# Layer 0 without the identity in its weights, and x loaded by halves of its features

### What does this kernel compute?

```python
w = weight[adapter_ids]                       # 64 of 16 matrices, 512 x 512
x = x + einsum('bsi,boi->bso', x, w)          # layer 0
base_out = einsum('bti,oi->bto', x, W) + b    # layer 1
lora_h = einsum('bti,bir->btr', x, lora_As[slots])
x = x + base_out + 2.0 * einsum('btr,bro->bto', lora_h, lora_Bs[slots])
```

### What does the change do?

The identity is no longer added to the weights of layer 0; VectorE adds a window's input while it takes the product from PSUM, both halves. x is loaded in units of 256 rows by 256 features: eight units of the first 256 features, then eight of the others. The first weights are loaded by halves of their input features, the second half behind the last units of x. Window 0 runs its products of the first features before the last four units are transposed, and the others after them. The integers (meta) are issued by ScalarE, and the constants are loaded in three parts. The diff, cut to its core:

```diff
+FHALF = D // 2
+UNITS = TILES
 PIECES = ((0, 2), (2, 2), (4, 2), (6, 2), (8, 2), (10, 2), (12, 2), (14, 1), (15, 1))
+PIECES_AHEAD_OF_W = 6
 TURN_BANKS = 5
+RAW_BY_ACT = tuple(range(UNITS // 2)) + (8, 10, 12, 14, 15)
 RAW_BY_DVE = (9, 11, 13, 15)
+FIRST = CAPS[0]
...
+        def x_from(k):
+            (u, n), (f, i) = PIECES[k], half_and_tile(PIECES[k][0])
+            return x[P * i:P * i + 2 * P * n, FHALF * f:FHALF * f + FHALF].rearrange("(t p) d -> p t d", p=P)
 
         def x_piece(k):
-            i, n = PIECES[k]
-            return w_raw[:, STAGE + i // C, i % C:i % C + n, :]
+            (u, n), (f, i) = PIECES[k], half_and_tile(PIECES[k][0])
+            return w_raw[:, STAGE + i // C, i % C:i % C + 2 * n, FHALF * f:FHALF * f + FHALF]
+
+        def first_half_of(r, row):
+            return xx[:, 0:2, (r + GAP) * T:(r + GAP) * T + T], x_all[:, 0:2, bass.ds(row, T)]
+
+        def rest_of(r, row):
+            c0 = 2 if r < FIRST else 0
+            return xx[:, c0:C, (r + GAP) * T:(r + GAP) * T + T], x_all[:, c0:C, bass.ds(row, T)]
...
-            sp.dma_start(mt[:, :], meta).then_inc(s_meta, 16)
-            for k, (i, n) in enumerate(PIECES):
-                sp.dma_start(x_piece(k), x[P * i:P * i + P * n, :].rearrange("(t p) d -> p t d", p=P)).then_inc(x_in[k], 16)
+            for k in range(PIECES_AHEAD_OF_W):
+                sp.dma_start(x_piece(k), x_from(k)).then_inc(x_in[k], 16)
...
-                    sp.dma_start(w_raw[:, 0, :, 0:2 * P], weights[bass.ds(a, 1), :, :, 0:2 * P]).then_inc(w_in[0], 16)
-                    sp.dma_start(w_raw[:, 0, :, 2 * P:D], weights[bass.ds(a, 1), :, :, 2 * P:D]).then_inc(w_first, 16)
+                    sp.dma_start(w_raw[:, 0, 0:2, :], weights[bass.ds(a, 1), :, 0:2, :]).then_inc(w_first, 16)
+                    for k in range(PIECES_AHEAD_OF_W, len(PIECES)):
+                        sp.dma_start(x_piece(k), x_from(k)).then_inc(x_in[k], 16)
+                    sp.dma_start(w_raw[:, 0, 2:C, :], weights[bass.ds(a, 1), :, 2:C, :]).then_inc(w_in[0], 16)
...
-            pool.wait_ge(s_cst, 16)
-            pool.wait_ge(w_in[0], 16)
-            add_identity(0, 0, 2)
-            pool.wait_ge(w_first, 16)
-            add_identity(0, 2, 2)
-            add_identity_to(1)
+            pool.wait_ge(s_cst, 32)
             pool.wait_ge(lora_rows_ready, 1)
             pool.wait_ge(rows_ready, 1)
             lora_b_in(0)
             lora_b_in(1)
-            add_identity_to(2)
+            add_identity_to_w1()
             for v in range(NA):
-                if v + 3 <= item(NA - 1):
-                    add_identity_to(v + 3)
...
-            act.dma_start(cst[:, :], consts).then_inc(s_cst, 16)
+            act.dma_start(mt[:, :], meta).then_inc(s_meta, 16)
+            act.dma_start(ident, consts[:, IDENT:IDENT + P]).then_inc(s_cst, 16)
+            act.dma_start(cst[:, 0:MASK], consts[:, 0:MASK]).then_inc(s_cst, 16)
...
-            def take_x1(v, to):
-                n = widest(v) * T
-                act.wait_ge(mm_half, 2 * v + 1)
-                act.activation(xx[:, 0:2, bass.ds(to, n)], banks(0)[:, :, 0:n], ACT.Copy).then_inc(x1_by_act, 1)
...
+            for u in RAW_BY_ACT[:UNITS // 2]:
+                raw_x(u)
+            act.dma_start(cst[:, MASK:IDENT], consts[:, MASK:IDENT]).then_inc(s_mask, 16)
+            act.wait_ge(table_ready, 1)
+            know_rows(0)
+            raw_ready(act, UNITS // 2)
+            for r in range(FIRST):
+                if r not in RANK_BY_DVE:
+                    first_rank(r, row[r])
+            for u in RAW_BY_ACT[UNITS // 2:]:
+                raw_x(u)
+                if u == 10:
                     know_rows(2 * RANKS_AT_ONCE)
-            raw_ready(act, TILES)
+            raw_ready(act, UNITS)
...
+            def turn_x(u):
+                f, i = half_and_tile(u)
+                pe.wait_ge(x_in[piece_of(u)], 16)
+                if f == 0 and u >= TURN_BANKS:
+                    raw_ready(pe, u - TURN_BANKS + 1)
+                if f == 1:
+                    raw_ready(pe, max(UNITS // 2, u - C + (2 if u in RAW_BY_ACT and u in RAW_BY_DVE else 1)))
+                for c in range(2):
+                    for t in range(2):
+                        mm = pe.transpose(turn_bank(u, c)[:, P * (2 * c + t):P * (2 * c + t) + P],
+                                          tile_in(i + t)[:, FHALF * f + P * c:FHALF * f + P * c + P], ident)
                 mm.then_inc(x_turned, 1)
...
-            for i in range(3, TILES):
-                turn_x(i)
-                if i % 2 == 1:
-                    keep_warm(1, P)
+            for u in range(3, UNITS // 2):
+                turn_x(u)
+            keep_warm(1)
+            pe.wait_ge(table_ready, 1)
+            pe.wait_ge(lora_rows_ready, 1)
+            pe.wait_ge(redo_ready, 1)
+            pe.wait_ge(pads_ready, 1)
+            at = load_values(pe, "from0_", T_FROM, 4, GAP * T, (GAP + B - 1) * T)
+            turn_x(8)
+            turn_x(9)
+            keep_warm(2, to=PA[:, 3, :])
+            turn_x(10)
+            turn_x(11)
+            keep_warm(1, to=PA[:, 3, :])
...
+            def block(v, at, ob, cs):
+                h, slot, n = ob // 2, item(v) % NW, widest(v) * T
+                for c in cs:
+                    mm = pe.matmul(banks(h)[:, ob % 2, 0:n], w_raw[:, slot, c, P * ob:P * ob + P],
+                                   xx[:, c, bass.ds(at, n)], start=(c == 0), stop=(c == C - 1))
+                if ob % 2 == 1 and C - 1 in cs:
+                    mm.then_inc(mm_half, 1)
+
+            def first_window(at):
+                pe.wait_ge(first_by_act, FIRST - up_to(FIRST, RANK_BY_DVE))
+                pe.wait_ge(first_by_dve, up_to(FIRST, RANK_BY_DVE))
+                pe.wait_ge(w_first, 16)
+                block(0, at, 0, (0, 1))
+                block(0, at, 1, (0, 1))
+                for u in range(12, UNITS):
+                    turn_x(u)
+                block(0, at, 2, (0, 1))
+                block(0, at, 3, (0, 1))
+                pe.wait_ge(ranks_by_act, FIRST - up_to(FIRST, RANK_BY_DVE))
+                pe.wait_ge(ranks_by_dve, up_to(FIRST, RANK_BY_DVE))
+                pe.wait_ge(w_in[0], 16)
+                for ob in range(C):
+                    block(0, at, ob, (2, 3))
+
             def window(v, at):
-                slot, n, need = item(v) % NW, widest(v) * T, ranks_for(v)
+                need = ranks_for(v)
                 pe.wait_ge(ranks_by_act, need - up_to(need, RANK_BY_DVE))
                 pe.wait_ge(ranks_by_dve, up_to(need, RANK_BY_DVE))
+                pe.wait_ge(w_in[item(v) % NW], 16 * (item(v) // NW) + 16)
                 for ob in range(C):
-                    h = ob // 2
                     if ob == 3 and v >= LAG - 1 and v % 2 == 1:
                         turn_a((v - LAG + 1) // 2)
                     if ob % 2 == 0:
-                        pe.wait_ge(w_diag, item(v) + 2 if v > 0 else h + 1)
-                        if v >= 1:
-                            pe.wait_ge((x1_by_act, x1_by_dve)[h], v)
-                    for c in range(C):
-                        mm = pe.matmul(banks(h)[:, ob % 2, 0:n], w_raw[:, slot, c, P * ob:P * ob + P],
-                                       xx[:, c, bass.ds(at, n)], start=(c == 0), stop=(c == C - 1))
-                    if ob % 2 == 1:
-                        mm.then_inc(mm_half, 1)
+                        pe.wait_ge(x1_ready, 2 * v + ob // 2 - 1)
+                    block(v, at, ob, range(C))
...
-            keep_warm(2)
-            pe.wait_ge(table_ready, 1)
-            pe.wait_ge(lora_rows_ready, 1)
-            pe.wait_ge(pads_ready, 1)
-            for v in range(NA):
+            first_window(at[0])
+            for v in range(1, NA):
...
-            def take_x1(v, to):
-                n = widest(v) * T
-                dve.wait_ge(mm_half, 2 * v + 2)
-                dve.tensor_copy(xx[:, 2:4, bass.ds(to, n)], banks(1)[:, :, 0:n]).then_inc(x1_by_dve, 1)
+                to, of = rest_of(r, row)
+                dve.tensor_copy(to, of).then_inc(ranks_by_dve, 1)
+
+            def take_x1(v, h, to, at):
+                n, obs = widest(v) * T, slice(2 * h, 2 * h + 2)
+                dve.wait_ge(mm_half, 2 * v + h + 1)
+                dve.tensor_tensor(xx[:, obs, bass.ds(to, n)], banks(h)[:, :, 0:n], xx[:, obs, bass.ds(at, n)], ALU.add)\
+                    .then_inc(x1_ready, 1)
...
+            know_rows(RANKS_AT_ONCE)
+            raw_ready(dve, UNITS // 2)
+            for r in RANK_BY_DVE:
+                if r < FIRST:
+                    first_rank(r, row[r])
+            for u in RAW_BY_DVE:
+                raw_x(u)
+                if u == 11:
+                    know_rows(3 * RANKS_AT_ONCE)
+            raw_ready(dve, UNITS)
...
+                take_x1(v, 0, to[v % 4], at[v % 4])
                 if v >= LAG and v % 2 == 0:
                     split_own((v - LAG) // 2)
                 if v == LAG - 1:
@@ -740,8 +803,9 @@
```

(112 more changed lines are left out.)

### Where does the old version spend its time?

How to read it: one execution, slowest core, us unless ns; L and a number is a source line. 1 busy time by engine, 2 the same in 40 slices (tenths; PEclk the granted TensorE clock), 3 DMA queues, 4 the chain that set the end, 5 groups by cost and what they waited for, 6 DMA issues and landing times.

```text
span 154.4 us, 3036 instructions
## 1 busy us (share of the span) xinstructions
PE 147.6 (96%) x964; PEld 134.1 (87%) x964; DVE 83.1 (54%) x163; ACT 54.8 (35%) x127; POOL 56.8 (37%) x53
## 2 busy tenths in 40 slices
PE   6999799999999999999999999999999999999990
PEld 5599589999898989899989998999898989898770
DVE  0753702784834467443854585468447644736831
ACT  3177611742362316503460346204400630434300
POOL 2000148436502680248304831583258126300500
PEclk9999999999999999999999999999999999999999
DMA  4999999999999997184918581332134202500322
GB/s 101 378 393 379 393 405 340 372 406 327 377 335 372 418 310 289 55 331 129 370 35 347 171 332 41 102 111 97 36 102 136 72 28 82 162 4 0 136 70 68
DMA packets 10767, 33.26 MB, mean 215 GB/s; under 512 B 2112, under 2 KB 3328, under 8 KB 8704
## 3 DMA queue, kind: packets, MB, share of 16 engines
q1 hardware_dynamic: 8016, 24.74, 45.7%
q0 software_dynamic: 2400, 7.87, 14.0%
q10 hardware_dynamic: 336, 0.46, 1.1%
HBM read 28.87 MB, written 4.19 MB: 214 GB/s over the span
## 4 chain that ended last, share of the span: by engine, by line
PE 87%; DVE 6%; DMA 2%; issue 2%; ACT 1%; DVEq 0%; ACTq 0%
PE PA L495 44%; PE PB L505 8%; PE PB L506 8%; PE PB L507 8%; PE PB L516 4%; PE PA L439 4%; PE PB L479 2%; DMA mt<-meta 2%; PE PB L525 2%; PE PB L524 2%; DVE o_tok L702 1%; PE PB L432 1%; PE PB L439 1%; ACT own L360 1%; PE PA L505 1%
## 5 line engine op out<-in xcount | busy, mean ns | idle before, releaser
L495 PE MATMUL PA<-xx,w_raw 128*128 x512 | 72.2, 298 | 1.1 <-DVE xx L659 1.1
L495 PEld LDWEIGHTS PA<-xx,w_raw 128*128 128x128 f32 x512 | 69.8, 191 | 3.3 <-issue 1.5
L307 POOL DMA_INDIRECT out<-o_tok,rows x14 | 17.6, 1256 | 58.7 <-DVE o_tok L702 58.4
L292 POOL TENSOR_TENSOR w_raw<-w_raw,cst 128x512 f32<-128x512 f32 (+1 forms) x18 | 22.5, 1248 | 25.3 <-DMA w_raw<-weights 25.1
L506 PE MATMUL PB<-w_lo,own 128*128 128x512 f32 x56 | 22.0, 393 | 0.0
L505 PE MATMUL PB<-w_hi,own 128*128 128x512 f32 x56 | 22.0, 393 | 0.0
L507 PE MATMUL PB<-w_hi,own 128*128 128x512 f32 x56 | 21.8, 389 | 0.0
L664 DVE COPY xx<-PA 128x256 f32 (+4 forms) x16 | 7.7, 479 | 20.7 <-PE PA L495 20.6
L352 ACT ACTIVATE xx<-PA 128x256 f32 (+4 forms) x16 | 6.9, 431 | 29.7 <-PE PA L495 29.6
L702 DVE TENSOR_TENSOR o_tok<-PB,bias_sb 128x512 f32<-128x512 f32 x14 | 9.5, 687 | 13.9 <-PE PB L525 13.9
L301 POOL DMA_INDIRECT b_raw<-lora_b,lora_rows x16 | 15.6, 975 | 3.9 <-issue 3.7
(11 more groups left out here) (97 smaller groups left out, 148.7 us busy)
## 6 DMA issues: line engine op xcount, KB each, us to landing
w_raw<-weights SPq DMA_DIRECT2D x15, 1024.0 KB, 10.8
w_raw<-x SPq DMA_DIRECT2D x7, 512.0 KB, 7.1
a_raw<-lora_a SPq DMA_DIRECT2D x64, 32.0 KB
w_raw<-weights SPq DMA_DIRECT2D x2, 512.0 KB, 7.3
w_raw<-w SPq DMA_DIRECT2D x1, 1024.0 KB, 11.4
w_raw<-x SPq DMA_DIRECT2D x2, 256.0 KB, 9.5
bias_sb<-bias SPq DMA_DIRECT2D x1, 256.0 KB, 13.0
b_raw<-lora_b,lora_rows POOLq DMA_INDIRECT x16, 6.2
```

Of the source, the lines that this page charges most:

```text
L292: pool.tensor_tensor(own, own, ident.unsqueeze(1).to_broadcast([P, blocks, P]), ALU.add).then_inc(w_diag, 1)
L307: pool.indirect_dma_start(out, bass.IndirectOffsetOnAxis(ap=rows[:, t:t + 1], axis=0), o_tok[:, t % NO, :], None).then_inc(o_out[t % NO], 16)
L495: mm = pe.matmul(banks(h)[:, ob % 2, 0:n], w_raw[:, slot, c, P * ob:P * ob + P], xx[:, c, bass.ds(at, n)], start=(c == 0), stop=(c == C - 1))
```

### How long did it take before?

| | |
|---|---|
| time, median of 3 runs | 156.97 us (156.85 to 157.28) |
| time of the profiled execution | 156.54 us |
| its span in the trace | 154.4 us |
| TensorE busy (PE) | 147.6 us, 96% |
| VectorE busy (DVE) | 83.1 us, 54% |
| ScalarE busy (ACT) | 54.8 us, 35% |
| GpSimd busy (POOL) | 56.8 us, 37% |
| granted TensorE clock | 1.0 of full speed in the mean |
| moved by the transfers | 33.26 MB, 215 GB/s in the mean |

### Faster or slower?

Change in run time: +4.5%.

The changed kernel takes 164.32 us (163.34 to 165.77), against 157.12 us for the kernel before, run beside it: a ratio of 1.045, 95% interval 1.040 to 1.050. It is slower by 4.5%; 154.8 us had been forecast. The profiled executions took 164.39 and 156.54 us. All ratios compare fast executions: the kernel before, unchanged, took up to 160.88 us in some slow ones beside the first experiments.

A forecast was written before the change was run, and what follows sets the result against it. TensorE was taken to set the time, the end moving with window 0's completion. Window 0 2.6 us sooner, less 0.4 us for VectorE's takes in four narrow windows, gave net 2.2 us: 154.8 us, range 153.3 to 156.9.

The forecast's parts named there:

- Half of window 0's products can run while the rest lands: Window 0 on TensorE: half its products, about 3.6 us, need only x's first features and half the weights, running during loading.
- The second half of the first weights lands near 19.7 us again: Loads before window 0's other half: same bytes near 390 GB/s, weights there about 19.7 us, last x copied about then.
- The bytes ahead of the last half of window 0 are the same: Window 0's other half needs the same bytes as before; window 0 should end near 23.3 us, 2.6 us sooner.
- VectorE's two takes: Narrow even windows: hand-offs, take and subtraction of 1.94 us against 1.86 us; about 0.1 us in each of four, 0.4 us.
- GpSimd's additions are off the path: GpSimd's additions in the kernel before: off the path, so removing them brings nothing by itself.
- The strongest way to be slower: TensorE, waiting between 12 and 20 us, loses full clock; window 0's rest and part of window 1 at half speed, 158.5 us; slower overall 0.14.

### Why was the prediction wrong?

The forecast was 154.8 us, 2.2 us less than before; measured were 164.32 us, 7.2 us more. **The main cause: the plan's table, for which the first weights wait, comes 4.1 us late (13.73 us instead of 9.63), because its integers and constants now travel behind x and TensorE works through the plan at its lower clock after the wait for them. So window 0 ends at 32.34 us instead of 25.95, and its new order makes up for none of it.** These 6.4 us are most of the 8.2 us by which the traced span grew. Putting the small loads' new order alone into the kernel before made its window 0 5.1 us later. Putting the integers alone first again in the changed kernel brought its table at 9.2 us and its window 0 3.1 us sooner; the other 3.3 us stayed. They belong to the new order of x and the first weights, and which part of that order costs them was not separated.

- *Half of window 0's products can run while the rest lands; this saves some 3.6 us.* The stretch that was to shrink did so, and by that size, but no time was gained. From the last transposes of x to the end of window 0 it took 25.95 - 15.83 = 10.1 us before and takes 32.34 - 25.85 = 6.5 us now; it is 6.5 us again with the small loads as before and with a longer warm-up, and 7.7 us with the integers first, where the clock fell to 0.73. But the last transposes begin 10.0 us later, and 10.0 - 3.6 = 6.4. Only 1.29 us of these 10.0 are TensorE waiting for x: the plan before them is late, and products moved ahead of them take TensorE's time as well. From the complete table to the end of window 0 it took 16.3 us in the kernel before, 18.6 in the changed kernel, and 17.4 to 23.2 in five variants of it, so in none of them did the new order shorten this part.
- *The second half of the first weights lands near 19.7 us again, and the last x is copied about the same moment, as the bytes are the same.* This is the step that failed, by taking the time of the requests as unchanged. The second half of the weights was asked for at 16.90 us instead of 11.51 and took 10.0 us to land instead of 8.2, so it was there at 26.9 us; the last x was copied at 27.0 us. The integers moved to ScalarE were treated as neutral. They were there at 5.1 us instead of 3.8, and the last small part of the constants, 2 KB, took 5.8 us from issue to landing, when x had gone ahead of it; with the integers first and the constants ahead of x it took 2.2 us. TensorE waited 2.5 us for the diagonal, and the transposes that stand ahead of the plan's next products in its program took 0.42 us each instead of 0.27. With a warm-up that lasts until the diagonal comes, they took 0.27 us, the table was 1.7 us sooner and window 0 ended 2.1 us sooner, so the clock is shown to be a part of this.
- *The bytes ahead of the last half of window 0 are the same, so its time is too.* This failed as well. With the table as early as 9.2 us, by the integers put first again, the last of x is still transposed only at 21.55 us and window 0 ends at 29.3 us, 3.3 us later than before: x's last quarter was asked for only at 10.7 us, behind the half of the first weights and with the next weights close behind it. The transfers were not idle there (388 GB/s between 16 and 20 us); which of them held x back was not separated. With all of x asked for at the start as well, it was the first weights that came late, at 20.5 us, and the kernel took 164.38 us: an early table and an early x did not help together. In the changed kernel itself the place of x's last quarter is worth about 1.2 us: asking for it at the start ended window 0 0.4 us sooner with a table 0.8 us later. The transfers all but stood still there, with 12 GB/s between 12 and 16 us where the kernel before moved 375.
- *VectorE's two takes cost 0.1 us in each of four narrow windows.* Right in kind, too small: 0.28 us each, 1.1 us in all. The chain was sized well: half a window, two hand-offs, take and subtraction were to take 1.86 + 1.94 = 3.80 us, and from the first product to the LoRA products it took 3.77. It was set against the 3.73 us of the window's products, but the LoRA products had begun 3.49 us behind the first product in the kernel before. The trace names VectorE's subtraction as what they wait for now; no run took it away.
- *GpSimd's additions are off the path.* Nothing speaks against it: 24 us of its work went, and no row shows a wait that ended sooner for it.
- *The strongest way to be slower is TensorE losing its clock between 12 and 20 us, with 158.5 us.* The clock did fall, but earlier and behind the wait for the diagonal: the changed kernel's transposes are slow from 8.9 us on, and with a longer warm-up they were not. The clock column of its own profile reads 1.00 there, so this rests on the durations; in the kernel before with the small loads alone changed the column shows 0.50 from 10 to 15 us, with the same slow transposes.

How the parts add up is only roughly known. The changed kernel with the small loads as before has a ratio of 1.021 (1.008 to 1.034), the kernel before with the small loads alone changed 1.029, and the whole change 1.045; but in the first of these the table was still 2.1 us late. Of the 1.8 us that were lost behind window 0, 1.1 are the wait for VectorE, and 0.4 are a wait of TensorE for LoRA rows still in flight at 37 us. From the end of window 0 to the end of the span it took 128.5 us in the kernel before, the same with the small loads alone changed in it, and 129.6 to 131.0 us in the changed kernel and its variants.

The Trainium skill says in "DMA: Bandwidth & Descriptors", section "Issuing engines are not separate DMA queues", that transfers issued by ScalarE, SyncE or GpSimd run on the same 16 engines and interleave, so that issuing on several saves only the time of issuing. The traces agree: ScalarE's 2 KB, issued 1.2 us behind the start of x on the other queue, took 5.8 us from issue to landing, and 2.2 us when ScalarE issued them ahead of x.

### What carries over to other kernels?

A request that depends on data (here the first weights, by the plan's table) has a time of its own: before a load is put behind it, find what sets that time, and keep the transfers filled until then. A few KB that a serial plan waits for go ahead of megabytes, whichever engine issues them: here 2 KB took 5.8 us behind x and 2.2 us ahead of it. A shorter stretch behind the last arrival is not yet a gain: sum it together with the arrival, from the same row (here the last transposes of x), and check it against a stretch that begins ahead of both (here from the table to the end of window 0, 16.3 us before and 18.6 after).

### What was not expected of the hardware?

The length of TensorE's wait did not decide whether it went on slowly. With the small loads put back in the changed kernel it waited 0.50 us for the plan, and its first product there took 0.65 us; the table came 2.1 us late, though the diagonal was late by 0.24 us only. With the longer warm-up it waited 0.53 us, and the product took 0.40. In the kernel before with the small loads alone changed it waited 2.68 us, and the product took 0.40 too: the slow transposes began there only at 10.8 us. What decides it was not settled.

The clock column of the profile can read 1.00 over a stretch in which the transposes take 0.42 us instead of 0.27, as in the changed kernel between 10 and 15 us; in the kernel before with the small loads alone changed it reads 0.50 with the same durations. The durations are the better witness.
